# Interleaving a gathered slot's four VectorE operations with the products of the next dense unit

### Which function is being tuned?

```python
x = x + L0(gn(x))    # 4-bit activations, 1-bit weights, 3x3 conv, batch norm, relu
x = x + L1(gn(x))
# L1: spectrum of the image, amplitude and phase, each through a deformable 3x3 conv
xf = rfft2(x);  amp, pha = abs(xf), angle(xf)
amp3, amp1 = deform_conv(amp, ...), conv1x1(amp)
pha3, pha1 = deform_conv(pha, ...), conv1x1(pha)
out_c = amp1*cos(pha3) + amp3*cos(pha1) + 1j*(amp3*sin(pha1) + amp1*sin(pha3)) + ...
out = conv5x5(abs(irfft2(out_c)))
# deform_conv: 9 taps; at each, 4 corners of the map weighted bilinearly at a position
# that a 3x3 conv of the map itself gives, then a product over (tap, channel)
xo = g_lt*gather(q_lt) + g_rb*gather(q_rb) + g_lb*gather(q_lb) + g_rt*gather(q_rt)
```

### What was edited?

`slot` on VectorE becomes a generator that stops after each of its first three operations. It isn't run where the list has the slot; it is kept in `woven`. A unit advances it by one operation after each of its four products (`step`, after the second product behind the next clamp), and finishes what is left at its end. A slot, a sum or a put that meets a pending slot finishes it first (on VectorE a sum has nothing else to do). Pieces do not: those that stand between a slot and the next unit now come before it. The other engines' code is the same, and so is the number of operations.

```diff
+            woven = []
+            def step():
+                if woven and next(woven[0], True):
+                    woven.pop()
+            def finish(q=0, n=0):
+                while woven:
+                    step()
             def unit(f, s):
...
                     if j == 1 and s + 1 < SUNITS:
                         clamps(f, s + 1)
+                    step()
+                finish()
             def slot(q, here):
+                finish()
+                woven.append(slot_steps(q, here))
+            def slot_steps(q, here):
...
                 v.tensor_tensor(rows, rows, weights..., ALU.mult).then_inc(weighted, 1)
+                yield
...
                 v.tensor_tensor(low, low, high, ALU.add).then_inc(weighted, 1)
+                yield
...
                 v.tensor_tensor(high[:, :, 0:C], low[:, :, 0:C], low[:, :, C:], ALU.add)...
+                yield
...
             def put(q, n):
+                finish()
...
-            program(dve, stage, unit=unit, slot=slot, put=put)
+            program(dve, stage, unit=unit, slot=slot, products=finish, put=put)
```

### What did one profiled run look like?

How to read it: one execution, slowest core, us unless ns; L and a number is a source line. 1 busy time by engine, 2 the same in 40 slices (tenths; PEclk the granted TensorE clock), 3 DMA queues, 4 the chain that set the end, 5 groups by cost and what they waited for, 6 DMA issues and landing times.

```text
span 8064.2 us, 112264 instructions
## 1 busy us (share of the span) xinstructions
PE 6281.0 (78%) x35346; PEld 3002.2 (37%) x35346; DVE 5015.0 (62%) x7933; ACT 3074.5 (38%) x6013; POOL 4762.9 (59%) x4612
## 2 busy tenths in 40 slices
PE   3588868888788887788868888788886888778875
PEld 2333323344333443344433343334343344333333
DVE  3477756676556665666665667556665666676751
ACT  2344323334333443334433344343433334333432
POOL 0277766655666565665656665666556666477760
PEclk7799989988889888999889988899898998999987
DMA  2222222122321222222222222222222222221220
GB/s 83 67 69 65 65 76 59 52 65 61 82 56 52 69 64 75 56 63 61 68 68 56 75 54 64 69 57 74 57 65 65 58 74 57 68 68 52 66 65 22
DMA packets 412186, 512.86 MB, mean 64 GB/s; under 512 B 304076, under 2 KB 314096, under 8 KB 404960
## 3 DMA queue, kind: packets, MB, share of 16 engines
q0 software_dynamic: 147456, 302.28, 14.3%
q1 hardware_dynamic: 264118, 203.08, 9.8%
HBM read 375.28 MB, written 116.50 MB: 61 GB/s over the span
## 4 chain that ended last, share of the span: by engine, by line
PE 58%; DVE 19%; issue 8%; ACT 8%; POOL 5%; DMA 1%; DVEq 1%; another core or an unknown queue 0%; SPq 0%; ACTq 0%; POOLq 0%
PE pair L1048 26%; PE ps_acc L1022 6%; POOL gath L624 5%; PE ring L986 5%; PE ring L905 4%; ACT prod L1280 3%; PE ps_def L1069 3%; DVE gath L1624 3%; DVE prod L1612 3%; ACT u L1080 3%; DVE gath L1629 2%; PE ring L950 1%; PE ring L867 1%; PE ring L878 1%; PE ps_x L1005 1%
## 5 line engine op out<-in xcount | busy, mean ns | idle before, releaser
L624 POOL DMA_INDIRECT gath<-table_d,idx_all x4608 | 4762.7, 1034 | 3065.6 <-issue 1572.6
L1048 PE MATMUL pair<-clamp_x,tab 128*128 128x392 f32 (+1 forms) x6912 | 3254.1, 581 | 968.8 <-DVE prod L1612 959.5
L1612 DVE SCALAR_TENSOR_TENSOR prod<-prod,pair 128x392 f32<-128x392 f32 (+1 forms) x3456 | 1932.9, 569 | 2046.1 <-PE pair L1048 1954.7
L1280 ACT ACTIVATE prod<-ps_y,y_bias 128x392 f32<-128x392 f32 (+1 forms) x3456 | 1772.3, 596 | 2660.6 <-PE ps_acc L1022 2418.0
L1048 PEld LDWEIGHTS pair<-clamp_x,tab 128*128 128x128 f32 x6912 | 1313.3, 211 | 2460.8 <-DVE prod L1612 1582.1
L1624 DVE TENSOR_TENSOR gath<-gath,wgt 128x1152 f32<-128x1152 f32 x512 | 692.3, 1352 | 333.2 <-DMA gath<-table_d,idx_all 327.9
L1080 ACT ACTIVATE u<-ring 128x448 f32<-128x448 f32 (+7 forms) x1376 | 605.9, 479 | 715.3 <-PE ring L950 188.8
L1022 PE MATMUL ps_acc<-prod,w_samp 128*32 128x392 f32 (+1 forms) x6912 | 776.7, 522 | 6.5 <-DVE prod L1612 6.5
L1600 DVE TENSOR_SCALAR clamp_x<-ps_x 128x392 f32<-128x392 f32 (+1 forms) x864 | 489.9, 567 | 21.0 <-PE ps_x L1005 21.0
L986 PE MATMUL ring<-u,w 128*32 128x392 f32 x5120 | 439.2, 498 | 11.0 <-ACT u L1080 11.0
L905 PE MATMUL ring<-u,w_off 128*64 128x448 f32 (+1 forms) x2048 | 426.1, 514 | 20.7 <-ACT u L1080 20.7
(11 more groups left out here) (155 smaller groups left out, 4211.0 us busy)
## 6 DMA issues: line engine op xcount, KB each, us to landing
gath<-table_d,idx_all POOLq DMA_INDIRECT x4608
table_d<-u SPq DMA_DIRECT2D x192, 210.0 KB
point_d<-u SPq DMA_DIRECT2D x32, 406.0 KB
u<-point_d SPq DMA_DIRECT2D x32, 406.0 KB
u<-in_x SPq DMA_DIRECT2D x8, 1568.0 KB
x_d<-u SPq DMA_DIRECT2D x8, 1568.0 KB
xg_d<-u SPq DMA_DIRECT2D x8, 1568.0 KB
u<-xg_d SPq DMA_DIRECT2D x32, 392.0 KB
```

What stands on the lines that cost most here:

```text
L624: pool.indirect_dma_start(gath[:, k % BUFS, n * CELL:(n + 1) * CELL], None, table_d[:, :], bass.IndirectOffsetOnAxis(idx_all[:, k, n:n + 1 ...
L1048: nc.tensor.matmul(bank[:, 0:size], tab[:, b * NB + br, j * 128:(j + 1) * 128], clamp_x[:, s % 2, 0:size], start=True, stop=True)\
L1280: nc.scalar.activation(prod[:, s % 2, j, 0:size], ps_y[:, 0:size], ACT.Relu, bias=y_bias[:, j:j + 1]).then_inc(relu_ready, 1)
L1612: v.scalar_tensor_tensor(rows, rows, 1.0, bank[:, 0:size], ALU.min, ALU.mult)\
```

### How fast was the old version?

| | us |
|---|---|
| median of 3 runs | 8056.27 |
| profiled execution | 8066.06 |
| its span | 8064.2 |
| TensorE matmul busy | 6281.0 (78%) |
| VectorE busy | 5015.0 (62%) |
| GpSimd busy | 4762.9 (59%) |
| ScalarE busy | 3074.5 (38%) |

### What happened to the run time?

Run time went down by 1.5%.

| | before | changed |
|---|---|---|
| median | 8055.24 us (8053.16 to 8058.39) | 7937.04 us (7924.66 to 7947.81, 4 runs) |
| ratio | | 0.9852, 95% interval 0.9835 to 0.9870 |
| profiled execution, its span | 8066.06, 8064.2 | 7947.81, 7946.0 |
| mean granted clock of TensorE | 0.889 | 0.904 |

What follows compares the result with a forecast made beforehand. With no engine full, a chain between TensorE and VectorE was taken as the bound. Order effects of +21 us and clock cost of +29 gave +50 on 8056, so 8106 us; range 7995 to 8185.

Steps and rivals of the forecast that it cites:

- the long cases: 10 slots a loop quad where TensorE waits over 3 us: 3.07 us goes, next unit 1.9 later, 2.5 before VectorE pieces.
- the sign of it: TensorE's wait for VectorE's products falling by much more than 50 us would show the in-unit price too high.
- the waits ahead of sums: Seven a quad, where a sum follows the woven unit: TensorE starts it 2.25 us later, 3.2 in a long case.
- The clock: New idle time ahead of 49 sums lowers TensorE's clock: 0.6 us each, +29; bounds nothing to 96 us.
- +21: Subtotal without clock: +24 for six loop quads, -3 for quad 0, 0 for quad 7.
- clock kept: Rival, chance 0.11: split waits never lower the clock, saving 1.78 us per long case, -133; 7944 us, or 7973.
- The gap term: The slot leaves the gap ahead of a unit: 1.5 us per short case, 3.07 per long, 47.7 a loop quad.
- Short cases: 11 slots a loop quad that cost TensorE about 1.5 us each: 17.0 us of gaps goes, 14.4 comes.
- in-unit price: What a woven slot adds to its unit: +0.86 us, +1.46 before VectorE pieces, 0 before a TensorE piece; long cases more.
- Free cases: 31 slots a loop quad that cost TensorE nothing before: 14.3 us comes, of which four sums take 2.25 each.
- Sums: Seven a quad start 2.25 us later, 3.2 in a long case; their matmuls slow by 0.6 each, +29.
- By quads: Each loop quad +4.0 us without clock, quad 0 -3, quad 7 0 because GpSimd bounds it.

Runs made afterwards that it cites:

- e2: Against the kernel before, only the 73 slots beside long VectorE pieces, with no TensorE piece, woven: 7866.2 us, ratio 0.9752.
- e3: Kernel before, order kept, with 3044 matmuls nobody reads put into TensorE's long waits, sized from the list's costs: 7959.9 us, ratio 0.9886.
- e10: Kernel before, order kept, with 5226 unread matmuls filling TensorE's waits of 2.4 us or more by measured length: 7860.8 us, ratio 0.9755.
- e8: Against the kernel before, only the 56 slots whose unit is followed directly by a sum woven: 8077.3 us, ratio 1.0021.
- the fillings: Unread matmuls in TensorE's measured long waits, in the kernel before and in the whole change: 7860.8 and 7870.2 us, +9.
- e12: Against the kernel before, long and short slots woven, TensorE's waits filled with unread matmuls by measured length: 7826.3 us, ratio 0.9713.
- e13: Changed kernel, all slots woven, with 3363 unread matmuls in TensorE's long waits for products by measured length: 7870.2 us, ratio 0.9773 to the kernel before.
- e1: Changed kernel with the 56 slots whose unit is followed by a sum run whole, all others woven: 7868.9 us, ratio 0.9757 to the kernel before.
- e7: Against the kernel before, only slots with TensorE work in their gap and no sum behind their unit woven: 8075.8 us, ratio 1.0023.

### Why was the prediction wrong?

**The step that failed** is the price of a woven slot inside the unit in the long cases: "by the same sum the next unit starts 1.9 us later, 2.5 with VectorE pieces behind it". That sum takes TensorE at the pace of the earlier trace rows, the full clock. But the prediction had itself read, in the earlier trace rows, that the unit behind a long wait runs mostly at the lower level. There VectorE isn't pressed: it has 1.6 us of idle time in the unit, and the woven operations fall into it. The price measured on VectorE was 0.88 at the place shown; over quads 1 to 6 the waits of TensorE that come later grew by 0.68 a long slot ((65.3 - 20.1) / 66). e2, e3 and e10 show it from three sides: weaving these slots alone gives 197 us, holding the clock up gives the order before 196, and with both the weaving adds 17. The prediction had named the sign of it: TensorE's wait for products falling by much more than 50 us. It fell by 220.

**A second step failed** that the total hides: "Behind it on TensorE stands the rest of the list, so nothing hides this", said of the waits ahead of sums. The waits came as forecast, and e8, which has them and no other change, is 20 us slower and not the 92 that the forecast's terms give (63 for the waits in six quads, 29 for the clock). TensorE's table products took 68 us less in e8, with the same operations.

**The clock** was entered as a cost alone, +29 at the sums. As a ledger: without the clock the forecast said +21 and the fillings measured +9; with it the change gained 118, so the clock is worth about -127 to the change, not +29. That +21 and +9 lie close is luck in part: the six loop quads were to lose 24 and gained 28, and quad 7 was to lose nothing and lost 23. By class, in the loop quads at kept clock, long and short slots brought -41 (e10 to e12) where the forecast's terms give -71 (9 long and 9 short slots a quad, 41.5 of gaps against 29.7 of costs). Free and sum slots brought +13 (e12 to e13) where they give +94 (5.2 and 10.5 a quad). Both were priced too high, and the errors cancel. The rival "clock kept" had a number close to the result (7944), but not its mechanism: it wanted the clock to stay up behind split waits and six records to save 1.78 us each time, 133 in all. Matmul busy time fell 12 us in all, 55 in the table products, and at the place shown the granted clock was still 0.60 and the six records took 4.22 us (0.93 + 3.29) for 4.29. The clock stays low there; VectorE no longer waits for TensorE.

**The gap term** (3.07 a long slot) is 3.03 at the place shown (5.97 to 2.94) and 2.33 on average. **Short cases**: gaps gone as forecast (1.6 each), in-unit price 0.82 each ((48.1 - 18.7) / 36; 0 to 1.46 forecast, by what follows). **Free cases**: behind those without a sum 5.2 a quad were forecast (3 x 1.46 + 0.86). The place at 3126.99 pays its 0.69, but within the change the waits there fell (104.3 to 80.6 in six quads); alone they cost 18 (e7).

**Sums**: 48 new waits, 1.96 each for 2.25; TensorE's time in them 285.7 to 328.2, +42 for +29. The waits and the slower matmuls are right in kind and near in size. What they are worth at the end isn't settled: 20 alone (e8), 68 to 76 within (e1), less than forecast in both.

**By quads**: the units of a loop quad, from the first to the last, took 919 us and take 898 (+4 forecast, without clock), those of quad 0 are 13 shorter, those of quad 7 12 longer (754.2 to 766.4) where 0 was forecast. GpSimd again waits for TensorE there only 5 us, as said, but its gathers got slower, 1029 to 1058 ns each, which the forecast didn't see. Quad 7 of the changed kernel, against the last of the earlier trace rows (the stretches hold 546 and 569 of the quad's 576 gathers):

```profile
L624 POOL DMA_INDIRECT gath<-table_d,idx_all x546 | 577.6, 1058 | 166.4 <-issue 161.5 <-PE pair L1048 4.0 <-PE ring L950 0.9
```

**Open**: why the four classes don't add up. Matmul busy time doesn't add up either: -87 (long), -46 (short), -3 (free) and -49 (sum) alone, -12 all together, so TensorE's clock is part of it. Which waits lower it wasn't followed place by place. Why quad 0 loses 8 us at kept clock wasn't followed either.

### What carries over to other kernels?

When two engines hand work to and fro and one comes out of a long wait at half clock, as TensorE did here, the other is no longer the tight one for some microseconds. Work woven into that stretch is cheap (0.88 us here in place of 2.29), and a price taken from an undisturbed stretch is wrong there. Read the granted clock at each place where a term of the sum is spent, not only where it might fall. Before reordering for such a gain, fill the long waits of TensorE with matmuls that nobody reads: here that alone gave more than the new order did (196 against 118, e10), and the choice of slots to weave (long and short, e12) brought 35 on top.

### What did the runs show of the hardware?

**A wait of TensorE costs twice.** 143 waits of 2.4 us or more cost 1.37 us each on average beyond their length (e10), at the places looked at through the engine that then waits for slow matmuls; the 595 us of added matmul time fitted into the waits. The Trainium skill, "TensorE: Matmul & The Clock Gate", section "HAM oscillation — how this bites in real kernels", counts the loss as TensorE's own slow time; the rows at 3169.89 and 3171.26 show it on VectorE, and the changed kernel shows that other work can cover it.

**Gathers slow down beside a slot's operations.** GpSimd's timeline of the changed kernel: the gather that starts with the multiplication at 3123.50 takes 2.12 us, its neighbour 0.94:

```profile
3122.30 0.94 POOL L624 DMA_INDIRECT gath<-table_d,idx_all  x1 [0.30 <-issue]
3123.55 2.12 POOL L624 DMA_INDIRECT gath<-table_d,idx_all  x1 [0.30 <-issue]
```

Counted by overlap in time from 3000 to 3900 us: of the 218 gathers of the kernel before that lie beside no VectorE work or beside products alone none takes over 1.2 us; beside one of a slot's multiplication or sums it is 34 of 141, and 86 of 145 in the changed kernel. Other VectorE work slows some too (23 of 179 before the change, nearly all beside operations on `u`). The products read one input from `pair`, the slot's three operations read both from SBUF. The Trainium skill, "GPSIMD Engine Reference", section "1. Specifications", says that GpSimd's SBUF interfaces are shared with VectorE and that instructions with two SBUF inputs contend; the counts agree. All gathers together took 212 us more in the changed kernel; with the free slots alone woven (e7) it was already 160. Why woven slots slow more gathers than whole ones was not tried. Of the stretches above only quad 7 got longer in the changed kernel.
